# The experts' first layer as two 64-row tiles, both token chunks side by side

**Profile.** One profiled execution on the slowest core, in us unless ns is written; L12 is line 12 of the kernel. 1 busy time (PEld: TensorE's weight loads), 2 busy tenths in 40 slices (PEclk: granted clock), 3 DMA queues, 4 the chain that ended last, 5 costly groups with the idle time before them and its releaser, 6 DMA issues.

```text
span 431.0 us, 6620 instructions
## 1 busy us (share of the span) xinstructions
PE 359.3 (83%) x2140; PEld 124.1 (29%) x2140; DVE 261.1 (61%) x559; ACT 213.0 (49%) x392; POOL 44.3 (10%) x38
## 2 busy tenths in 40 slices
PE   4462869999998899899987999899998999927961
PEld 4111213333332233233332333233333332313310
DVE  1031498999988089655986389567986851421322
ACT  2020015666665276654663666664677766623521
POOL 9011020020003020000103020000220000110001
PEclk9995967999999899989999999999999999975897
DMA  9649600041077012700095032400300030000041
GB/s 189 145 84 196 148 1 1 3 115 36 2 156 128 1 31 47 171 4 1 14 201 93 0 74 76 97 2 1 98 3 0 24 79 4 14 12 0 2 99 24
DMA packets 17862, 25.60 MB, mean 59 GB/s; under 512 B 4512, under 2 KB 12960, under 8 KB 17840
## 3 DMA queue, kind: packets, MB, share of 16 engines
q1 hardware_dynamic: 17840, 25.31, 27.8%
HBM read 20.94 MB, written 4.36 MB: 59 GB/s over the span
## 4 chain that ended last, share of the span: by engine, by line
PE 51%; DMA 18%; DVE 12%; SPq 8%; issue 5%; ACT 3%; POOL 1%; POOLq 0%; ACTq 0%; DVEq 0%
PE bank L556 10%; PE bank L541 9%; DMA xs<-x 9%; PE bank L532 8%; PE bank L490 6%; DVE mx L895 5%; PE bank L626 5%; DMA kst<-qk_dram 4%; PE bank L646 3%; SPq L309 3%; PE bank L632 2%; PE bank L623 2%; DMA qk_dram<-parts 2%; SPq L325 1%; DMA wgb<-gate_dram 1%
## 5 line engine op out<-in xcount | busy, mean ns | idle before, releaser
L895 DVE TENSOR_REDUCE mx<-bank 128x1 f32<-128x512 f32 x256 | 164.9, 684 | 46.5 <-PE bank L532 45.5
L747 ACT ACTIVATE pt<-bank 128x512 f32<-128x512 f32 x256 | 137.9, 595 | 79.0 <-PE bank L541 78.5
L532 PE MATMUL bank<-kst,qst 96*128 96x512 bf16 x256 | 92.4, 397 | 11.4 <-DMA kst<-qk_dram 6.0
L556 PE MATMUL bank<-pt,vv 128*32 128x256 f32 x1024 | 78.8, 391 | 1.6 <-DVE osb L918 1.5
L541 PE MATMUL bank<-qst,kst 99*128 99x512 bf16 x256 | 79.3, 390 | 0.7 <-ACT pt L747 0.4
L490 PE MATMUL bank<-xs,wtok 128*64 128x512 f32 x128 | 33.9, 676 | 17.8 <-DMA xs<-x 17.8
L532 PEld LDWEIGHTS bank<-kst,qst 96*128 96x128 bf16 x256 | 24.5, 98 | 73.5 <-DVE mx L895 36.3
L556 PEld LDWEIGHTS bank<-pt,vv 128*32 128x32 f32 x1024 | 21.9, 108 | 50.2 <-issue 21.0
L626 PE MATMUL bank<-h1t,pk 128*128 128x512 f32 x64 | 34.3, 657 | 0.7 <-issue 0.7
L402 POOL TENSOR_TENSOR st<-st,halfpow 128x8 f32<-128x8 f32 x8 | 13.1, 1640 | 206.7 <-DVE st L947 206.7
L731 ACT ACTIVATE raw<-bank 64x512 f32<-64x512 f32 x8 | 4.7, 590 | 56.1 <-POOL comb L419 32.6
(11 more groups left out here) (104 smaller groups left out, 269.0 us busy)
## 6 DMA issues: line engine op xcount, KB each, us to landing
xs<-x SPq DMA_DIRECT2D x8, 1024.0 KB, 10.5
wgb<-gate_dram SPq DMA_DIRECT2D x16, 256.0 KB, 4.5
qk_dram<-parts SPq DMA_DIRECT2D x24, 128.0 KB, 2.4
qst<-qk_dram SPq DMA_DIRECT2D x8, 192.0 KB, 2.9
kst<-qk_dram SPq DMA_DIRECT2D x8, 192.0 KB, 3.5
qst<-qk_dram SPq DMA_DIRECT2D x8, 128.0 KB, 3.0
kst<-qk_dram SPq DMA_DIRECT2D x8, 128.0 KB, 3.4
out<-y SPq DMA_DIRECT2D x8, 128.0 KB, 2.3
```

The source lines that it names most:

```text
L532: pe.matmul(bank[:, :], qst[0:KS, h, 128 * m:128 * m + 128], kst[0:KS, h, c * HALF:(c + 1) * HALF], start=True, stop=True).then_inc(sm_ful ...
L556: mm = pe.matmul(ot_bank[32 * j:32 * j + 32, 0:256], vv[:, m, h, :], pt[:, m % NPT, 256 * j:256 * j + 256], start=(m == 0), stop=(m == NT ...
L747: act.activation(pt[:, s % NPT, c * HALF:(c + 1) * HALF], r_bank[t.bank("r", key, 3)][:, :], ACT.Exp, scale=SCALE).then_inc(r_free, 1)
L895: dve.tensor_reduce(mx2[:, h, m, c:c + 1], sm_bank[t.bank("sm", key, 3)][:, :], AX.X, ALU.max).then_inc(sm_free, 1)
```

**Old kernel.**

| | us |
|---|---|
| median of 3 runs (lowest to highest) | 435.61 (431.28 to 444.7) |
| the profiled execution's own time | 433.11 |
| its span | 431.0 |
| TensorE matmul busy | 359.3 (83%) |
| VectorE busy | 261.1 (61%) |
| ScalarE busy | 213.0 (49%) |
| 140 to 230 us: TensorE / VectorE / ScalarE busy | 84.56 / 61.95 / 50.99 |
| 390 to 431 us: TensorE / VectorE / ScalarE busy | 25.93 / 9.44 / 13.97 |

**Reference program.**

```python
def _experts_mlp(x, eW1, eb1, eW2, eb2, eW3, eb3):      # x (.., 64), E = 4
    h = jax.nn.relu(jnp.einsum('baf,efh->ebah', x, eW1) + eb1[:, None, None, :])   # 64 -> 128
    h = jax.nn.relu(jnp.einsum('ebah,ehg->ebag', h, eW2) + eb2[:, None, None, :])  # 128 -> 64
    o = jnp.einsum('ebag,ego->ebao', h, eW3) + eb3[:, None, None, :]               # 64 -> 64
    return jnp.moveaxis(o, 0, -1)
...
all_out = _experts_mlp(x, eW1, eb1, eW2, eb2, eW3, eb3)
shared = _shared_mlp(x, sW1, sb1, sW2, sb2, sW3, sb3)   # 64 -> 64 -> 128 -> 64, relu between
gates = jax.nn.softmax(x @ gW + gb, axis=-1)
topv, topi = jax.lax.top_k(gates, 2)
topw = jax.nn.softmax(topv, axis=-1)
sel = jnp.take_along_axis(all_out, topi[:, :, None, :], axis=-1)
return shared + jnp.sum(sel * topw[:, :, None, :], axis=-1)
```

**Patch.** The normalised tokens, transposed, lie in PSUM with chunk 0 of the tokens in rows 0 to 63 and chunk 1 in rows 64 to 127. ScalarE now also copies this bank whole to a new tile `h1d` (128x512), beside `h1t` (64 rows of features, a row of ones for the biases, 1024 columns), which the other steps still use. The experts' first weights are held twice, in rows 0 to 63 and 64 to 127; chunk 0 is multiplied by the upper copy, chunk 1 by the lower one, each with 64 rows of contraction instead of 128. The bias of this layer leaves the weights and is given to ScalarE's activation. All feed-forward steps are reordered so that the two chunks of a step follow each other, the stages are assigned anew, and VectorE's weighing of both chunks comes at stage 24.

```diff
@@ -44,7 +44,7 @@
 for _name, _rows, _cols in (
     ("ident", 128, 128), ("dft", 128, CG * PATCH), ("wt", 128, 16 * 64), ("wqk", 128, 128), ("wv", 128, 64),
     ("wo", 128, 64), ("bo", 128, 1),
-    ("s1", 128, 64 + E), ("e1", 128, 128 * E), ("s2", 128, 128), ("e2", 128, 64 * E), ("eb2", 128, 2),
+    ("s1", 128, 64 + E), ("e1", 128, 128 * E), ("s2", 128, 128), ("e2", 128, 64 * E), ("eb1", 128, E), ("eb2", 128, 2),
     ("w3", 128, 64), ("s3", 128, 64), ("e3", 128, 128),
 ):
     PACK[_name] = (_rows, _at, _cols)
@@ -64,16 +64,16 @@
 EARLY_TOKENS = 5
 SHARE_AT, RANK_AT, CHOOSE_AT, GATES_AT = 12, 13, 14, 15
 
-WEIGH_AT = {19: 0, 24: 1}
+WEIGH_AT = {24: (0, 1)}
 LAST_AT, R2T_AT, T01_AT, VAR2_AT, NORM2_AT = 25, 27, 28, 28, 30
 
-FFN_STEPS = [("s1", 0), ("s1", 1)] + [(k, ch) for ch in range(2) for k in ("e0", "e1", "e2", "e3", "s2", "p0", "p1")]
-STEP_STAGES = (10, 10, 11, 14, 14, 14, 16, 18, 18, 19, 19, 20, 21, 22, 23, 24)
+FFN_STEPS = [(k, ch) for k in ("s1", "e0", "e1", "e2", "e3", "s2", "p0", "p1") for ch in range(2)]
+STEP_STAGES = (10, 10, 11, 11, 14, 14, 16, 16, 18, 18, 20, 20, 21, 21, 23, 23)
 FFN_AT = {_s: [k for k, at in zip(FFN_STEPS, STEP_STAGES) if at == _s] for _s in range(STAGES)}
 assert FFN_AT[LOGITS_AT]
 
-FFN_ALONE_AT = {STEP_STAGES[0] + _n: [k] for _n, k in enumerate(FFN_STEPS)}
-ALONE_LOGITS_AT, ALONE_SHARE_AT, ALONE_GATES_AT = (STEP_STAGES[0] + _n for _n in (2, 4, 8))
+FFN_ALONE_AT = {STEP_STAGES[0] + _n: FFN_STEPS[2 * _n:2 * _n + 2] for _n in range(len(FFN_STEPS) // 2)}
+ALONE_LOGITS_AT, ALONE_SHARE_AT, ALONE_GATES_AT = (STEP_STAGES[0] + _n for _n in (1, 2, 4))
 
 
 
@@ -223,6 +223,7 @@
         zero = sb("zero", [128, NT * H])
         h1 = sb("h1", [128, NT, D])
         h1t = sb("h1t", [128, N])
+        h1d = sb("h1d", [128, HALF])
         y = sb("y", [128, NT, D])
         s1o = sb("s1o", [128, 2, HALF])
         logits = sb("logits", [E, N])
...
@@ -449,7 +450,7 @@
 
 
             m_read = {"t01": (ao_done, 4, 2), "t23": (ao_done, 4, 4), "aot": (comb_done, 2, 2), "wo": (r1_done, 1, 1),
-                      "r1t": (xc_done, 2, 1), "h1t": (h1t_done, 2, 2), "gl": (gl_done, 1, 1), "gt": (gwt_done, 1, 1),
+                      "r1t": (xc_done, 2, 1), "h1t": (h1d_done, 1, 1), "gl": (gl_done, 1, 1), "gt": (gwt_done, 1, 1),
                       "r2t": (xc_done, 2, 2), "tok": (raw_done, 2, 2)}
 
             def m_slot(t, key):
@@ -623,7 +624,10 @@
                     mm = pe.matmul(bank[0:64 + E, :], w("s1"), h1t[:, s], start=True, stop=True)
                 elif kind[0] == "e":
                     e = int(kind[1])
-                    mm = pe.matmul(bank[:, :], w("e1")[:, 128 * e:128 * e + 128], h1t[:, s], start=True, stop=True)
+                    if (e, ch) == (0, 0):
+                        pe.wait_ge(h1d_done, t.p + 1)
+                    half = slice(64 * ch, 64 * ch + 64)
+                    mm = pe.matmul(bank[:, :], w("e1")[half, 128 * e:128 * e + 128], h1d[half, :], start=True, stop=True)
                 elif kind == "s2":
                     mm = pe.matmul(bank[:, :], w("s2"), s1o[:, ch, :], start=True, stop=True)
                 else:
@@ -767,6 +771,7 @@
                 for g in range(2):
                     act.activation(h1t[0:64, g * HALF:(g + 1) * HALF], m_bank[64 * g:64 * g + 64, :],
                                    ACT.Copy).then_inc(h1t_done, 1)
+                act.activation(h1d[:, :], m_bank[:, :], ACT.Copy).then_inc(h1d_done, 1)
 
             def ffn_step(t, kind, ch):
                 key = ("p", kind, ch)
@@ -777,7 +782,8 @@
                     act.activation(logits[:, ch * HALF:(ch + 1) * HALF], bank[64:64 + E, :],
                                    ACT.Copy).then_inc(logits_done, 1)
                 elif kind[0] == "e":
-                    dst, src, bias = e1o[:, ch, int(kind[1]), :], bank[:, :], 0.0
+                    e = int(kind[1])
+                    dst, src, bias = e1o[:, ch, e, :], bank[:, :], w("eb1")[:, e:e + 1]
                 elif kind == "s2":
                     dst, src, bias = s2o[:, ch, :], bank[:, :], 0.0
                 else:
@@ -1030,7 +1036,8 @@
                 if s == CHOOSE_AT:
                     choose(p)
                 if s in WEIGH_AT:
-                    weigh_experts(t, WEIGH_AT[s])
+                    for ch in WEIGH_AT[s]:
+                        weigh_experts(t, ch)
                 if s == R2T_AT:
                     centre(t, "r2t")
                 if s == VAR2_AT:
@@ -1106,8 +1113,9 @@
     put("w3", a["L0_ffn_sb3"][None], D)
     put("w3", a["L0_ffn_eb3"], GATE_ROW)
     for e in range(E):
-        put("e1", a["L0_ffn_eW1"][e], 0, 128 * e)
-        put("e1", a["L0_ffn_eb1"][e][None], D, 128 * e)
+        for half in range(2):
+            put("e1", a["L0_ffn_eW1"][e], D * half, 128 * e)
+        put("eb1", a["L0_ffn_eb1"][e][:, None], 0, e)
         put("e2", a["L0_ffn_eW2"][e], 0, 64 * e)
         put("eb2", a["L0_ffn_eb2"][e][:, None], 64 * (e % 2), e // 2)
         put("e3", a["L0_ffn_eW3"][e], 64 * (e % 2), 64 * (e // 2))
```

More of the change, by code:

```diff
@@ L262, in vit_layer @@
         max_done, mpart_done, comb_done, r1_done = (sem(n) for n in ("max_done", "mpart_done", "comb_done", "r1_done"))
-        xc_done, sq_done, var_done, rstd_done, h1_done, h1t_done, y_done = (
-            sem(n) for n in ("xc_done", "sq_done", "var_done", "rstd_done", "h1_done", "h1t_done", "y_done"))
+        xc_done, sq_done, var_done, rstd_done, h1_done, h1t_done, h1d_done, y_done = (
+            sem(n) for n in ("xc_done", "sq_done", "var_done", "rstd_done", "h1_done", "h1t_done", "h1d_done", "y_done"))
         logits_done, vv_done = (sem(n) for n in ("logits_done", "vv_done"))
```

**Estimate beforehand.** The prediction took TensorE's in-order queue to bound the kernel between about 60 and 310 us, and a chain the tail. It summed 6.5 - 1 + 2.5 - 1 = 7 us off 435.6 and predicted 428 us, range 420 to 438.

**Effect.** The edit cost 1.1% of the run time.

The changed kernel took 437.74 us (median of 26 runs, 434.65 to 443.5) against 435.05 us of the kernel before on the same chips (26 runs). The ratio is 1.0107, with a 95% interval of 1.0076 to 1.0137: slower by about 1%, some 4.7 us.

A forecast was written before the change was run, and what follows sets the result against it.

The forecast's parts named there:

- TensorE is the busiest engine, so time taken off its queue mostly comes off the end; only the tail hangs on a chain: Between about 60 and 310 us TensorE is busiest (84.56 of 90 us from 140 to 230); only the one-image tail is chain-bound.
- 1 us for this wait: Full run: one or two pairs per turn are swallowed by the wait for the next image's keys, 1 us off the gain.
- A pair of row tiles saves 0.5 to 0.6 us: Experts' first layer: overlap gives up to 0.94 us a pair; with the wait for ScalarE's bank, 0.5 to 0.6 us.
- Half a microsecond a pair over the full turns, less 1 us: Three full turns: pairs save some 6.5 us in all, less 1 us for the wait for the next image's keys.
- 2.5 us in the tail: Last image alone: gate transposition stands behind fewer steps, 2.5 us saved, though VectorE's choice of the gates may bind first.
- Slower only if row tiles run one after the other, about 439 us: Expert layer: without overlap nothing is saved, copy, bias and bunched evictions stay, about 439 us; slower by over 2%: chance 0.12.
- ScalarE's dearer work: Bias makes an eviction 687 instead of 597 ns, 2.9 us in all, plus four copies, 2.4 us; charged 1 us, ScalarE half idle.

**Why the direction was wrong.**

The prediction was 428 us, 420 to 438 us, faster. The kernel became slower, 437.74 us against 435.05 us, ratio 1.0107. That still lies in the range, at its upper edge, for a reason that the prediction did not name.

**The main cause.** The change gives the feed-forward steps new stages. With them work moved from in front of the wait for the next image's keys to behind it: between the store of the gates, which the loads of the keys follow in the queue, and the product that needs the keys, the kernel before had 4.8 us of feed-forward work and the changed one 2.9 us. TensorE came to the wait earlier, the keys hardly did, and behind the wait stood more work and a longer stretch at half clock. In the two turns in which all three images are in work, stages 10 to 26 can be cut in three, with VectorE's copies of a finished head as marks of the stages (first turn / second turn, us, one profile each):

| | before | changed | new order alone, no tiles | changed, s2 one stage earlier |
|---|---|---|---|---|
| stage 10 until TensorE is at the wait | 28.10 / 28.09 | 26.23 / 26.23 | 26.59 / 26.59 | 27.96 / 27.96 |
| the wait for the keys | 1.96 / 1.59 | 3.81 / 2.98 | 4.22 / 2.57 | 2.92 / 1.09 |
| keys until stage 26 | 20.57 / 18.94 | 22.94 / 21.53 | 22.92 / 21.48 | 18.12 / 18.13 |

The first two rows add up to nearly the same before and after (30.06 and 30.04 us, 29.68 and 29.21 us). The loss is in the third, 2.4 and 2.6 us, and that row is the same without the row tiles. With three useless products in the wait, which kept the granted clock at 1.00, the changed kernel took 19.85 us there in both turns, and the kernel before 18.94 us in the turn in which its clock stayed at 1.00. By these rows the moved work costs 0.9 us a turn, and the half clock 3.1 and 1.7 us where it cost the kernel before 1.6 us and nothing; the s2 pair, which now stands there, took 3.62 and 3.20 us instead of 1.88 us. Together with the waits the two turns lost 4.5 us, about the whole 1%.

Four runs show the cause. The new order alone, with none of the row tiles, took 442.8 us against 436.5 us. Three useless products in each wait kept the clock up and brought the changed kernel back to the time before (ratio 0.9997), while two of them did nothing measurable for the kernel before (1.0033). Moving the s2 pair by one stage, to the front of the wait, did the same (1.0008) and adds no work.

**"TensorE is the busiest engine, so time taken off its queue mostly comes off the end; only the tail hangs on a chain."** This is the step that failed. An engine that is busy 94% of a stretch can still have its few idle microseconds at fixed points, and time saved in front of one only makes it arrive earlier. Here each loop turn has such a chain: TensorE cannot go on before the keys are there; their load is queued behind the store and the spreading of the gates, and the gates hang on VectorE's choice of the experts. That store was issued 17.9 us after stage 10 before the change and 17.2 us after it, with the row tiles or without them. Between stage 10 and the wait TensorE was 1.87 us earlier with the change, 1.5 us by the new order and 0.36 us by the row tiles, as the run without tiles shows. All of it went into the wait, which grew by 1.85 us in the first turn; in the second it grew by 1.4 us and the keys came 0.5 us sooner, and they did so without the tiles as well (29.16 us from stage 10 to the keys, 29.21 us with them). The prediction charged 1 us for this wait, over all turns; it had taken the wait as fixed. It had not asked which steps the new table of stages puts in front of it and behind it, and the clock it left out.

**"A pair of row tiles saves 0.5 to 0.6 us."** The mechanism was right, the size too large. In the changed kernel's last full turn, with TensorE at full clock, this is the timeline of one pair:

```profile
341.39 0.38 PE L533 MATMUL bank<-kst,qst 96*128 96x512 bf16 x1
341.70 0.68 PEld L630 LDWEIGHTS bank<-h1d,pk 64*128 64x128 f32 x4 [0.43 <-ACT pt L751]
341.70 1.50 PE L630 MATMUL bank<-h1d,pk 64*128 64x512 f32 x4
...
343.14 0.39 PE L533 MATMUL bank<-kst,qst 96*128 96x512 bf16 x1
```

And two single products in the same turn of the kernel before:

```profile
349.32 0.38 PE L532 MATMUL bank<-kst,qst 96*128 96x512 bf16 x1
349.54 1.88 PE L626 MATMUL bank<-h1t,pk 128*128 128x512 f32 x4
351.35 0.64 PE L556 MATMUL bank<-pt,vv 128*32 128x256 f32 x8
```

ScalarE's exponentials around the start of the pair:

```profile
340.83 1.69 ACT L751 ACTIVATE pt<-bank 128x512 f32<-128x512 f32 x3
```

From start to next start the pair takes 343.14 - 341.70 = 1.44 us, the two singles 351.35 - 349.54 = 1.81 us: 0.37 us less. The tile pair also starts 0.31 us after the start of the product ahead of it instead of 0.22 us, so 0.28 us remain. The Trainium skill, in "TensorEngine Tiling (Array Packing)", section "Key Properties", says that changing the tiling mode drains the engine; the 0.09 us here agree with it, though no run takes them apart. In this pair the four records start at 341.700, 342.082, 342.233 and 342.616 us, first, second, first and second tile. The second tile starts 0.38 us late: its weights wait for the second of these exponentials, which empties its bank until 342.03 us. And the two passes of a float32 product stand 0.53 us apart where the passes of the single products stand 0.43 us apart (349.539, 349.971). That is why the overlap gives 20% and not 50%. Where no bank was in the way, in the last pair of the tail, both tiles started at 408.34 us and the pair took 1.13 us, at full clock. The prediction's 0.5 to 0.6 us allowed for the wait for the bank, but not for the wider passes and the entry.

**"Half a microsecond a pair over the full turns, less 1 us."** Even where neither keys nor clock are in the way, little arrives. Stages 10 to 26 of the last full turn, at granted clock 1.00 in both, first the kernel before, then the changed kernel with the useless products (which has none of them in this turn); windows with the columns span, busy time of TensorE, of its weight loads, VectorE, ScalarE, GpSimd, clock, DMA share, GB/s:

```profile
326.60:367.20 40.60, 40.35 (x246) 13.37 (x245) 21.15 (x57) 29.06 (x54) 0.00 (x0) 1.00 0.11 28
```

```profile
329.80:370.20 40.40, 39.59 (x246) 12.68 (x245) 21.06 (x56) 29.91 (x55) 0.00 (x0) 1.00 0.11 28
```

Summed from the start of each record to the start of the next on TensorE, the eight products went from 7.32 to 5.65 us, but the scores from 7.65 to 8.68 us and the maxima from 4.76 to 5.34 us. From stage mark to stage mark the stretches are 40.61 and 40.49 us (the windows are rounded), so 0.1 us is left. The 1.7 us came back as 0.4 us at the four entries into tile mode, 0.45 us at the gates (their transposition now stands behind fewer steps, in front of VectorE), 0.5 us where a score product waits for a bank behind ScalarE's two evictions of p1, now side by side, and smaller gaps. The same page of the Trainium skill, section "PSUM Bottleneck", warns that tiling speeds up TensorE and not the emptying of PSUM; the second tile's 0.38 us above agrees with it.

**"2.5 us in the tail."** From the copy of the normalised tokens to the last layer the chain took 28.7 us before (389.99 to 418.70) and 26.8 us after (394.92 to 421.75): 1.9 us less, near the forecast. Up to the transposition of the gates it took 15.63 us before and 13.22 us after, and the chain now runs through VectorE's choice of the gates (403.03 to 408.00 us), as the prediction had thought possible. But the tail of one and the same code differed by 2.8 us between two profiles (54.6 us in the kernel before, 51.8 us in its copy with useless products elsewhere), with different stretches at half clock, so this is not settled.

**"Slower only if row tiles run one after the other, about 439 us."** The time came near that figure, but the tiles did overlap (25.7 us of busy time for 34.3 us). The number fitted and the reason did not.

**What stays open.** ScalarE's dearer work (bias and extra copy, charged with 1 us) was not measured by itself; its busy time rose by 3.9 us (213.0 to 216.9), where 5.3 us of work was added by the prediction's count. Open is also how much the row tiles are worth when the stages suit them. The best version that was run, with the s2 pair one stage earlier, took 96.2 us over stages 10 to 26 of the two loop turns, 3.1 us less than the kernel before, and yet its runs are level with it (1.0008). Single profiles cannot say where that went: stage 10 of the first loop turn, with no feed-forward step in front of it, came anywhere between 151.8 and 157.3 us in the eight profiles. Last, in four of eight profiles the clock was half for 3 to 7 us around stage 9 of the last full turn, the changed kernel's among them and also a kernel without tiles, behind the same idle 1.2 us as in the profiles where it was not. The half clock made stages 2 to 10 of that turn 19.38 instead of 17.84 us in the changed kernel's profile. Whether it is chance or comes with the order was not tried.

**What to carry to other kernels.**

When a change makes work cheaper on the busiest engine, list the points where that engine still waits for a transfer, follow the transfer back through its queue to what lets it start, and add up the work between that point and its use, before and after. If the sum shrinks, the saving is idled away, and an idle TensorE may pay again at half clock. A table of stages is tuned to the old costs: moving one step pair by one stage was worth as much here as the whole loss. Cutting the span at the wait, in front of it, in it and behind it, shows more than the totals.

**What was not expected of the hardware.**

Useless products can pay: three of them (2.74 us of TensorE) in each of two waits made the changed kernel about 1% faster, because the granted clock stayed at 1.00. The fall of the clock did not follow the length of the idle time alone: it fell after 1.96 us in one trace and not after 2.92 us in another, at the same place of the program. Two 64-row tiles started together when both of their banks were free (1.13 us a pair), and 0.38 us apart when ScalarE still emptied one. And two 64-row tiles in float32 took 1.44 us against 1.81 us of two full products, while four float32 products in 64-column tiles (second layer, 128 rows) took 1.87 us from start to next start, about the time of two full ones.
